# Start-up work of an eight-stage pipelined kernel spread over its first passes, with another order of the engines' queues

### What does this kernel compute?

```python
x = x + softmax_attention(layernorm(x))   # causal, biases on q, k, v and output
x = x + golden_gated_ffn(layernorm(x))    # 8 experts of 128, all computed, weighted per token
x = x + alibi_attention(layernorm(x))     # see below
x = x + fp4_ffn(layernorm(x))             # weights and activations quantised in blocks of 16

# alibi_attention
scores = q @ k.T * scale - slopes[:, None, None] * abs(distance)
s = scores / (abs(scores) + 1.0)
p = ((s + 1.0) * 0.5) ** power            # power is 2
probs = p / (p.sum(-1) + 1e-6)
```

### What was edited?

The loads are in three groups with a semaphore each: nine first loads, three of the packed weights, eleven others. The engines' waits ahead of the bodies are for the first group. Clearing the operands of the second attention is on GpSimd in body -2. VectorE splits the slopes and makes half-size position rows in body -3, ScalarE spreads the slopes in body -2, and SyncE places the 28 rows in body -1. The load of sequence 1 is issued ahead of the bodies. The packed weights are quantised in bodies -3 and -2 and transposed in body -2. `split` is also defined on GpSimd, but not called.

In every body several items stand at other places in the queues. TensorE: the hunk below, and further down `max_pair` 0, 2 and 3, `downs` 3, `scores1` 3 and 5, `route`, `f1_turn`, mostly by one or two items. ScalarE: `copy_x0T` behind `copy_qk("a1")` and the table load, `exp_pair` 2 behind `copy_qk("a0")`, `a1_rcp` 1 ahead of `a1_abs` 2, `square` 3 and 4 and both parts of the routing earlier. VectorE: `hidden` 1 to 3, both `split` of a0, `combine`, `norm(3)`, and the steps of `f1_quant_x` and `f1_quant_h`. SyncE and GpSimd have no such moves.

```diff
@@ -115,7 +115,8 @@
         PAIR_COLS = 2 * BLK
         work = sb("work", [P, (RING0 + RING1 + RRING) * PAIR_COLS + 2 * E * T])
 
-        rows = work[0:1, 0:5 * H * T // 2].bitcast(BF16).rearrange("p (r h t) -> p r h t", r=5, h=H)
+        rows = work[0:1, 0:3 * H * T // 2].bitcast(BF16).rearrange("p (r h t) -> p r h t", r=3, h=H)
+        pos = work[0:1, 3 * H * T // 2:3 * H * T // 2 + PAIRS * T].bitcast(BF16).rearrange("p (r h t) -> p r h t", r=2, h=PAIRS)
...
@@ -286,11 +294,12 @@
 
         block = ctx.enter_context(nc.Block())
 
-        loads = [(WQ["a0"], wq0), (WK["a0"], wk0), (WV["a0"], wv0), (WO["a0"], wo0), (bq, bq0), (bk, bk0),
-                 (bv, bv0), (bo, bo0.partition_broadcast(P)), (Wg, wg), (Wu, wu), (Wd, wd),
-                 (Wr, wr), (tempb, temp.partition_broadcast(P)), (pw, power.partition_broadcast(P)),
-                 (WQ["a1"], wq1), (WK["a1"], wk1), (WV["a1"], wv1), (WO["a1"], wo1), (fdn, fd), (slope, slopes)]
-        N_LOADS = len(loads) + 2
+        first_loads = [(WQ["a0"], wq0), (WK["a0"], wk0), (bq, bq0), (bk, bk0), (bv, bv0), (WO["a0"], wo0),
+                       (bo, bo0.partition_broadcast(P)), (slope, slopes), (pw, power.partition_broadcast(P))]
+        fp4_loads = [(fgu[:, 0, :, :], fg.rearrange("(c p) k -> p c k", p=FP)),
+                     (fgu[:, 1, :, :], fu.rearrange("(c p) k -> p c k", p=FP)), (fdn[:], fd)]
+        loads = [(WV["a0"], wv0), (Wg, wg), (Wu, wu), (Wd, wd), (Wr, wr), (tempb, temp.partition_broadcast(P)),
+                 (WQ["a1"], wq1), (WK["a1"], wk1), (WV["a1"], wv1), (WO["a1"], wo1)]
 
...
@@ -303,27 +312,31 @@
                 sp.dma_start(X[0][:], x[n].rearrange("(t p) d -> p t d", p=P)).then_inc(x_loaded, 16)
 
             load_x(0)
+            for dst, src in first_loads:
+                sp.dma_start(dst[:], src).then_inc(first_loaded, 16)
+            for dst, src in fp4_loads:
+                sp.dma_start(dst, src).then_inc(fp4_loaded, 16)
             for dst, src in loads:
                 sp.dma_start(dst[:], src).then_inc(w_loaded, 16)
-            for i, src in enumerate((fg, fu)):
-                sp.dma_start(fgu[:, i, :, :], src.rearrange("(c p) k -> p c k", p=FP)).then_inc(w_loaded, 16)
-
-            sp.wait_ge(const_ready, 1)
-            sp.wait_ge(setup_dve, 1)
-            by_slope = rows[:, 0:3].rearrange("o i (p j) t -> o j i p t", j=2)
-            for j in range(2):
-                r = HALF * j + QK_ROWS
-                for k in range(2):
-                    sp.dma_start(KS["a0"][k][r:r + 3], ones3[:, 0:PAIRS]).then_inc(setup_rows, 16)
-                    sp.dma_start(QS["a1"][k][r:r + 3], by_slope[:, j]).then_inc(setup_rows, 16)
-                    sp.dma_start(KS["a1"][k][r + 3:r + 6], by_slope[:, j]).then_inc(setup_rows, 16)
-                    sp.dma_start(QS["a1"][k][r + 3:r + 6],
-                                 rows[:, 4, None, 0:PAIRS].to_broadcast([1, 3, PAIRS, T])).then_inc(setup_rows, 16)
-                    sp.dma_start(KS["a1"][k][r:r + 3],
-                                 rows[:, 3, None, 0:PAIRS].to_broadcast([1, 3, PAIRS, T])).then_inc(setup_rows, 16)
-                    sp.dma_start(QS["a1"][k][r + 6:r + 7], ones3[0:1, 0:PAIRS]).then_inc(setup_rows, 16)
-                    sp.dma_start(KS["a1"][k][r + 6:r + 7],
-                                 half_row[:, None, :].to_broadcast([1, PAIRS, T])).then_inc(setup_rows, 16)
+            load_x(1)
+
+            def place_rows():
+                sp.wait_ge(const_ready, 1)
+                sp.wait_ge(rows_ready, 1)
+                sp.wait_ge(setup_pool, 1)
+                settle(sp)
+                by_slope = rows[:].rearrange("o i (p j) t -> o j i p t", j=2)
+                count_of = lambda k: pos[:, k, None].to_broadcast([1, 3, PAIRS, T])
+                half = half_row[:, None, :].to_broadcast([1, PAIRS, T])
+                for j in range(2):
+                    r = HALF * j + QK_ROWS
+                    for k in range(2):
+                        q, z = QS["a1"][k], KS["a1"][k]
+                        for dst, src in ((KS["a0"][k][r:r + 3], ones3[:, 0:PAIRS]), (q[r + 3:r + 6], count_of(1)),
+                                         (z[r:r + 3], count_of(0)), (q[r + 6:r + 7], ones3[0:1, 0:PAIRS]),
+                                         (z[r + 6:r + 7], half), (q[r:r + 3], by_slope[:, j]),
+                                         (z[r + 3:r + 6], by_slope[:, j])):
+                            sp.dma_start(dst, src).then_inc(setup_rows, 16)
...
+                if isinstance(i, int) and i == -1:
+                    place_rows()
                 if active(a1):
                     keep_parts("a1", a1)
                     stack("a1", a1, par)
                 if active(nn):
                     keep_parts("a0", nn)
                     stack("a0", nn, par)
-                if active(e3) and not (isinstance(i, int) and e3 == 0):
+                if active(e3) and not (isinstance(i, int) and e3 < 2):
                     load_x(e3)
...
             pe.wait_ge(const_ready, 1)
-            pe.wait_ge(w_loaded, 16 * N_LOADS)
+            pe.wait_ge(first_loaded, 16 * len(first_loads))
             mm(MB[:, 0:D], bv[:].to_broadcast([P, P]), WO["a0"][:], start=True, stop=True).then_inc(setup_bias, 1)
-            pe.wait_ge(setup_dve, 1)
...
-                pe.wait_ge(setup_dve, 2)
+                pe.wait_ge(w_loaded, 16 * len(loads))
+                pe.wait_ge(setup_dve, 1)
...
                         pe.wait_ge(setup_rows, 16 * 28)
+                        pe.wait_ge(scaled, 1)
...
@@ -654,33 +671,30 @@
                     scores0(a0, par, 0)
                 if active(f0):
                     ups(f0, 0)
+                if active(t1):
+                    values("a1", t1, 3)
+                if active(f0):
+                    ups(f0, 1)
+                if active(a1):
+                    make_v("a1", a1, par)
                 if active(nn):
                     make_qk("a0", nn, par)
-                if active(t1):
-                    values("a1", t1, 3)
-                if isinstance(i, int) and i == -1:
-                    turn_fp4_weights()
                 if active(a0):
                     scores0(a0, par, 1)
-                if active(a1):
-                    make_v("a1", a1, par)
-                if active(f0):
-                    ups(f0, 1)
                 if active(t1):
                     turn_out("a1", t1)
+                if active(f0):
+                    ups(f0, 2)
                 if active(a0):
                     scores0(a0, par, 2)
                 if active(f0):
-                    ups(f0, 2)
+                    ups(f0, 3)
                 if active(a0):
                     scores0(a0, par, 3)
                 if active(t1):
                     turn_normalised("a1", t1)
                 if active(a0):
                     values("a0", a0, 0)
-                if active(f0):
-                    ups(f0, 3)
-                if active(a0):
                     scores0(a0, par, 4)
                 if active(t1):
                     project("a1", t1)
@@ -689,12 +703,12 @@
                     scores0(a0, par, 5)
                 if active(f0):
                     downs(f0, 0)
+                if active(nx):
+                    max_pair(nx, odd, 0)
                 if active(a0):
                     scores0(a0, par, 6)
                 if active(f0):
                     downs(f0, 1)
-                if active(nx):
...
@@ -939,6 +962,8 @@
                     copy_xT(2, f0, MB)
                 if active(a0):
                     silu_gates(a0, 0)
+                if isinstance(i, int) and i == -2:
+                    spread_slopes()
 
             run_bodies(act, body)
...
-                    ins.then_inc(setup_pool, 1)
+                    ins.then_inc(setup_step, 1)
...
+                    dve.wait_ge(setup_step, self.k)
+
+            st = Setup()
+            for z in QS["a0"] + KS["a0"]:
+                st.mark(V_.memset(z[:], 0.0))
+            st.mark(V_.memset(V["a0"][:], 0.0))
+            st.mark(V_.memset(half_row[:], 0.5))
+            st.wait()
             slot_of = lambda h: 16 * (h // GH % 2)
-            st = Setup()
-            for a in ("a0", "a1"):
-                for z in QS[a] + KS[a]:
-                    st.mark(V_.memset(z[:], 0.0))
-                st.mark(V_.memset(V[a][:], 0.0))
+            for h in range(H):
+                c = slot_of(h) + DH
+                st.mark(V_.memset(V["a0"][:, :, h, c:c + 1], 1.0))
+            dve.wait_ge(const_ready, 1)
+            dve.wait_ge(setup_bias, 1)
+            V_.tensor_tensor(bo[:], MB[:, 0:D], bo[:], ALU.add).then_inc(bias_ready, 1)
+
+            def split_slopes():
+                st.mark(V_.tensor_copy(slope_b[:, 0], slope[:]))
                 st.wait()
-                for h in range(H):
-                    c = slot_of(h) + DH
-                    st.mark(V_.memset(V[a][:, :, h, c:c + 1], 1.0))
```

(169 more changed lines are left out.)

21 lines of the change are left out of this document (1 added, 20 removed).

### Where does the old version spend its time?

The page is one execution under the profiler, slowest core; times in us unless marked ns, Lnnn a source line. Parts: engine busy times, 40 slices in busy tenths (PEclk is TensorE's granted clock), DMA queues, the critical chain, the costliest instruction groups (busy, mean ns, idle before and its releaser), DMA issues. The chain is left out here.

```text
span 1986.5 us, 40320 instructions
## 1 busy us (share of the span) xinstructions
PE 1625.8 (82%) x12813; PEld 978.1 (49%) x12813; DVE 1438.9 (72%) x3615; ACT 1385.1 (70%) x2059; POOL 762.5 (38%) x1008
## 2 busy tenths in 40 slices
PE   0267889898998889888998889889999889888644
PEld 0135455555555555555555555555555555555422
DVE  5545678778778877877778787877877877776644
ACT  1034777777777877777777877877777787777662
POOL 1013344444344344444344434444434443334311
PEclk9978777888878877888888877888888877788766
DMA  2112121222222211222212222122212222111100
GB/s 63 47 35 81 64 63 61 75 76 64 65 68 74 62 64 51 74 74 71 62 64 75 69 64 64 53 74 75 66 62 70 75 64 62 50 49 49 49 27 9
DMA packets 106087, 122.30 MB, mean 62 GB/s; under 512 B 19940, under 2 KB 89220, under 8 KB 101928
## 3 DMA queue, kind: packets, MB, share of 16 engines
q1 hardware_dynamic: 106024, 121.52, 19.6%
HBM read 90.79 MB, written 29.62 MB: 61 GB/s over the span
## 5 line engine op out<-in xcount | busy, mean ns | idle before, releaser
L802 ACT ACTIVATE work<-sc 128x768 f32<-128x768 f32 x256 | 207.5, 811 | 213.1 <-PE sc L506 211.7
L1095 DVE TENSOR_REDUCE mx<-max_scores 128x6 f32<-128x768 f32 x256 | 244.5, 955 | 135.5 <-PE max_scores L479 130.2
L1443 POOL TENSOR_TENSOR work<-work,wts_all 128x512 f32<-128x512 f32 x128 | 221.4, 1740 | 291.2 <-DVE work L1218 277.1
L1421 POOL TENSOR_SCALAR_AFFINE_SELECT work<-work 128x512 f32<-128x512 f32 x256 | 164.2, 647 | 349.8 <-ACT work L822 346.2
L809 ACT ACTIVATE work<-sc,mhalf 128x768 f32<-128x768 f32 x256 | 228.2, 891 | 94.8 <-PE sc L506 92.9
L1126 DVE SCALAR_TENSOR_TENSOR work<-sc,work 128x768 f32<-128x768 f32 x256 | 242.7, 952 | 63.3 <-ACT work L817 38.4
L543 PE MATMUL ot<-work,V_a 128*32 128x256 f32 (+1 forms) x4096 | 256.2, 382 | 0.8 <-POOL work L1421 0.8
L503 PE MATMUL sc<-QS_a,KS_a 64*128 64x256 bf16 x1024 | 160.7, 311 | 113.3 <-DVE work L1126 83.7
L817 ACT ACTIVATE work<-work 128x768 f32<-128x768 f32 x256 | 215.8, 843 | 8.1
L815 ACT ACTIVATE work<-work 128x768 f32<-128x768 f32 x256 | 215.9, 844 | 1.1
L822 ACT ACTIVATE work<-work 128x768 f32<-128x768 f32 x256 | 210.4, 834 | 0.3 <-DVE work L1126 0.2
(11 more groups left out here) (184 smaller groups left out, 3301.8 us busy)
## 6 DMA issues: line engine op xcount, KB each, us to landing
wts_all<-wts_dram SPq DMA_DIRECT2D x32, 1024.0 KB, 4.9
parts_a<-qkp_a SPq DMA_DIRECT2D x128, 192.0 KB, 2.1
QS_a<-parts_a SPq DMA_DIRECT2D x128, 96.0 KB
KS_a<-parts_a SPq DMA_DIRECT2D x128, 96.0 KB
QS_a<-parts_a SPq DMA_DIRECT2D x128, 64.0 KB
KS_a<-parts_a SPq DMA_DIRECT2D x128, 64.0 KB
x_in<-in_x SPq DMA_DIRECT2D x32, 128.0 KB, 2.1
QS_a<-parts_a SPq DMA_DIRECT2D x128, 32.0 KB
```

The costliest lines, as they stand in the source:

```text
L802: A(PT["a0"][p % RING0][:], SC[1][:, :, 0:BLK], ACT.Exp, scale=DH ** -0.5).then_inc(at["a0", "p_exp"], 1)
L1095: V_.tensor_reduce(mx3[:, 2 * p:2 * p + 2, :], MX[:, :, 0:BLK].rearrange("p j (b k) -> p j b k", k=P), AX.X, ALU.max).then_inc(s_max_read, 1)
L1421: return G.affine_select(out=z, in_=z, compare_op=ALU.is_ge, fill=fill, base=0, pattern=[[0, 2], [0, 2], [1, P]], channel_multiplier=-1)
L1443: G.tensor_tensor(z, z, wts_all[:, :, 2 * u:2 * u + 2].rearrange("p t e -> p e t"), ALU.mult).then_inc(s_weighed, 1)
```

### What were the times without the change?

| quantity | value |
|---|---|
| time, median of 3 runs | 1988.17 us (1987.51 to 1990.83) |
| profiled execution, own time | 1988.28 us |
| its span | 1986.5 us |
| TensorE busy | 1625.8 us (82%) |
| VectorE busy | 1438.9 us (72%) |
| ScalarE busy | 1385.1 us (70%) |
| GpSimd busy | 762.5 us (38%) |

### What did the forecast say?

The prediction took VectorE's wait and set-up before the first normalisation, then SyncE's queue, to bound the start. It summed 1988 - 36 (start) - 6 (order) = 1946 us, with a range of 1910 to 1968 us.

### Faster or slower?

The kernel now needs 2.7% less time.

The changed kernel takes 1937.03 us (median of 4 runs, 1933.68 to 1937.79) against 1987.84 us of the kernel before, a ratio of 0.9732 (95% interval 0.9718 to 0.9746): 50.8 us less. The profiled execution took 1936.37 us, its span is 1934.6 us.

A forecast was written before the change was run, and what follows sets the result against it.

The forecast's parts named there:

- loop term: In the loop bodies, the new queue order wins 0.2 us a body, 6 us in all, uncertainty about 0.7 us a body.
- 36 us of start: Before the first exponential, the earlier start takes 36 us off a path which nothing later gives slack to.
- first normalisation at 11 us: At the start, the first normalisation follows nine small loads, at about 11 us instead of 30 us.
- packed weights done near 42 us: On VectorE, the 19.5 us quantisation begins at about 16 us, runs beside transfers and is done near 42 us.
- 28 placements issued from 38 to 58 us: In SyncE's queue, row placements still cost 20.2 us, wait for GpSimd's clearing and become the start's longest link.
- first exponential near 73 us: At the start's end, it follows the placements, sequence 1's transfers (10 to 11 us) and the maxima's, instead of 109.3 us.
- the rest of the way: At the start, the maxima's transfers after sequence 1's transfers, ahead of the first exponential, given 4 to 5 us.
- nothing later would absorb the start's gain: After the first exponential, no later slack takes back the 36 us, so all of it comes off the whole time.
- The body's length: In the loop, each body was taken as 59 us, from a 118.00 us stretch with TensorE busy 107.69 us.
- what can be won: In each loop body, TensorE's idle time, at most 5 us, was taken as the limit of the order's gain.
- The rival reading: In the bodies, four fillers leave ScalarE short, costing 1.5 us each, 45 us in all, about 1997 us; chance of slower 0.07.
- the prediction estimated 7 us: On GpSimd at the start, the clearing that placements wait for takes about 7 us, estimated from 0.91 us each on VectorE.

### Why was the prediction right, with its loop term too small?

**The main cause.** The kernel became 50.8 us faster because its pipeline starts about 35 us earlier (first exponential at 74.15 us instead of 109.26 us), and because the new order of the queues makes each of the 24 loop bodies take 54.59 us instead of 55.45 us. With the new start-up alone the ratio was 0.9813 and the body stayed at 55.43 us; with the new order alone the ratio was 0.9882, the body took 54.60 us and the first exponential stayed at 108.49 us. (A body is one pass of the pipeline's loop; its length is read from the starts of `y`, the operation that ends a sequence.) The forecast was 1946 us from 36 us of start and 6 us of order; measured were 1937.03 us.

**The start was sized right, with two errors in it that cancel.** Forecast and measured, step by step: first normalisation at 11 us, measured 9.91 us; packed weights done near 42 us, measured 42.31 us; 28 placements issued from 38 to 58 us, measured 35.0 to 55.5 us; first exponential near 73 us, measured 74.15 us. What made this possible was to follow one resource, SyncE's queue. It spent about 0.7 us on each of the 28 placements (the DMAs that put constant rows in place), 20 us in all before the change and after it, and the question is what stands behind them. The exact hit on the exponential holds some luck. The placements ended 2.5 us sooner than forecast, so sequence 1's transfers behind them were issued by 66.0 us; the forecast gave the rest of the way 4 to 5 us, for the maxima's transfers (row maxima of the scores), and it took 8.2 us. The last link was another one: TensorE's queue holds the transposes of sequence 2 ahead of sequence 0's first scores, and they waited until 72.55 us for the normalisation of sequence 2, whose load SyncE had issued at 66.18 us. SyncE's queue was the bottleneck in this reading too. The near hit on the packed weights holds luck as well: 5.5 us of those 42.31 us are a VectorE instruction that stood still beside GpSimd's memsets, which the forecast didn't have.

Two runs show what the start hangs on. With the placements put back ahead of sequence 0's own transfers the first exponential started 17.8 us later and the last output 20.4 us later (16.5 us by the ratios of whole times). With the engines waiting for all loads again, everything was 8.5 to 8.7 us later from the first normalisation to the last output (6.4 us by the ratios). If the two add up, which no run shows, they are 26 of the 35 us; the remaining 9 us were not taken apart by a run. A likely source, argued and not shown, is what else left the path ahead of the first normalisation, where VectorE had spent 12.6 us (17.19 to 29.83 us) on small set-up and row copies.

**That nothing later would absorb the start's gain held nearly.** Of 35.1 us at the first exponential, 32.7 us were left at sequence 1's output. The loop has the same period however early it is entered: 54.59, 54.59 and 54.61 us a body in three kernels with the new order (the changed one, placements put back, all loads waited for), whose first exponentials start at 74.15, 91.97 and 82.8 us. With the new start-up alone less was left at sequence 1's output, 28.7 us of 34.4 us, but that run was on a chip where the kernel before took 4.7 us more, so the difference may be the chip's.

**The term that was mis-sized is the order.** The prediction took 0.2 us a body for the new order of the queues, 6 us in all, with an uncertainty of 0.7 us a body. Measured were 0.86 us a body and 19.7 us over the loop, with little net at the ends. This difference alone is more than the 9 us by which the forecast missed. Two things were wrong in the reasoning. The body's length was said to be 59 us, half of a stretch of 118 us that had been picked by eye; by the outputs it is 55.45 us, so that stretch held 2.1 bodies and not two. And what can be won was taken from TensorE's idle time, at most 5 us a body. In fact the new order left TensorE more idle (7.1 us a body against 5.7 us) and less busy (47.5 against 49.7 us): the same matmuls ran at a mean granted clock of 0.87 instead of 0.85 and 0.80 in the two halves of a stretch of four bodies.

**VectorE's queue gained as well.** In the last layer's quantisation one VectorE multiplication took 2.09 us in each loop body with all queues in the old order, beside a GpSimd multiplication that was already running, and 0.88 us with the new order, behind it. These 1.2 us a body are of the size of the 0.86 us that the body won. That they are its cause isn't shown: with TensorE's or ScalarE's queue alone set back the instruction took 0.88 us too, and the bodies were longer. Which wait of the loop the new order shortens stays open.

**The clock goes with the order, but did not buy as much as it seems to.** The clock has two levels, 1.2 and 2.4 GHz, so by an estimate from these means 0.825 is 35% of the time at the lower one and 0.87 is 26%: 19.4 us a body before and 14.2 us after. The Trainium skill, in "TensorE: Matmul & The Clock Gate", section "Terms", puts the penalty at the throttled time times (1 - K/N), which is one half here. By that page's rule 5.2 us less would be an estimated 2.6 us a body. The trace agrees in size, with 2.2 us less busy time.

TensorE's busy time fell by 2.2 us a body, but the body shrank by only 0.86 us, as TensorE waited 1.3 us longer. So TensorE's busy time alone does not set the loop's length, although it fills 87% of it. Whether the higher clock causes the shorter body, or the new order causes both, no run here can tell, since none changes the clock without the order.

**The rival reading, that four fillers between the first two score pairs would starve ScalarE and cost 1.5 us a body, did not come true.** (Between those pairs stand five items in the new order and three in the old.) Before its exponentials ScalarE waited for scores 36.6 us in the stretch from 1000 to 1221 us before the change and 31.8 us in the same stretch after it. But an order of queues can lose much. With only TensorE's queue set back to the old order, beside the new ones of VectorE and ScalarE, a body took 59.63 us and the kernel 4.1% more than before the change; with only ScalarE's set back, 57.99 us and 1.6% more. So a part of the reordering costs several times what the whole wins. VectorE's queue was not set back alone, and which single moves carry the 0.86 us stays open.

### What carries over to other kernels?

At the start of a deep pipeline, list what the DMA-issuing queue does in order, with the cost of each issue, and put whatever the first iteration needs ahead of what only a later stage needs; a microsecond won ahead of the first stage reached the last output nearly whole. Give the loads that the first stage needs a semaphore of their own. Read a loop's period from the starts of one operation that occurs once in each body, and judge an order of queues for all engines together: one queue's order alone says little. The busiest engine's idle time doesn't tell the gain: here TensorE's idle time grew by 1.3 us a body while the body became 0.86 us shorter.

### What did the runs show of the hardware?

- **A tiny VectorE instruction took 5.68 us while GpSimd cleared memory.** In the timeline of the changed kernel:

```profile
26.32 3.54 POOL L1437 MEMSET QS_a<- 128x2048 bf16 x2
...
26.59 0.69 DVE L998 TENSOR_TENSOR qv<-qv,qm 88x512 f32<-88x512 f32 x1
...
28.59 5.68 DVE L984 TENSOR_SCALAR qsc<-qmax 128x22 f32<-128x22 f32 x1
...
33.29 0.94 POOL L1437 MEMSET V_a<- 128x1024 f32 x1
```

  The same operation took 0.18 us in the kernel before. It ended at 34.27 us, with the last of five consecutive memsets, and took 5.68 or 5.69 us in the same place in all five other kernels with the new start-up. A VectorE `tensor_tensor` at 26.59 us, beside the first memset, took 0.69 us, as the same one did without a memset beside it (18.26 us). The Trainium skill, "SBUF — State Buffer", section "Who interferes with whom", says that VectorE and GpSimd share a port pair under an exclusive lock, and names `tensor_scalar` among the operations that can take it; the trace agrees with such a lock, and here VectorE stayed shut out over several GpSimd instructions. The 5.5 us delayed the packed weights. That they did not delay the first exponential is argued and not tested: SyncE was busy with the placements until 55.5 us, and the load that the exponential waited for came behind them.

- **A VectorE multiplication took 2.09 us beside a long GpSimd one and 0.88 us behind it.** Before the change, two instructions of the loop (GpSimd's ends at 811.75 us, 0.76 us before VectorE's):

```profile
810.24 1.51 POOL L1443 TENSOR_TENSOR work<-work,wts_all 128x512 f32<-128x512 f32 x1
810.42 2.09 DVE L974 TENSOR_TENSOR hq<-qv,qsc 128x704 f32<-128x704 f32 x1
```

  After it, with GpSimd's finished at 827.84 us:

```profile
826.32 1.52 POOL L1500 TENSOR_TENSOR work<-work,wts_all 128x512 f32<-128x512 f32 x1
828.04 0.88 DVE L999 TENSOR_TENSOR hq<-qv,qsc 128x704 f32<-128x704 f32 x1
```

  From 600 to 1500 us it took 2.07 to 2.10 us each time before and 0.88 us each time after.

- **Clearing the same bytes as 16-bit elements took nearly twice as long.** A query or key operand took GpSimd 3.54 us for two, 1.77 us each, written as 2048 elements of 16 bits, and VectorE 0.91 us each, written as 1024 elements of 32 bits. The engine makes little difference: `V_a`, 1024 elements of 32 bits, took GpSimd 0.94 us (33.29 us above) and VectorE 0.91 us. On VectorE, in the kernel before:

```profile
1.09 0.91 DVE L993 MEMSET QS_a<- 128x1024 uint32 x1 [1.09 <-PEq L1532]
...
5.38 0.91 DVE L994 MEMSET V_a<- 128x1024 f32 x1 [0.16 <-issue]
```

  The clearing on GpSimd took 8.5 us (26.32 to 34.85 us), where the prediction estimated 7 us. Spreading the slopes took ScalarE 10.60 us after the change and had taken VectorE 6.68 us before it.

- **The granted clock shown was no guide between 40 and 60 us.** The stretch from 40 to 60 us of the changed kernel is shown with clock 1.00, yet the pair of 128x256 matmuls that fills the maxima's bank took 0.61 us there and 0.39 us at 88.76 us:

```profile
57.99 0.61 PE L489 MATMUL max_scores<-causal,identb 128*128 128x256 bf16 x2 [1.06 <-DVE mx L1126]
...
88.76 0.39 PE L489 MATMUL max_scores<-causal,identb 128*128 128x256 bf16 x2
```

  The durations look like the lower level followed by the higher one, which the granted clock shown for that stretch does not say.
